# A graph layer in chunks of edges: each chunk is finished directly behind its own products

## The diff under test

The finish of chunk c moves from step c+1 to the end of step c, on the three engines at once. TensorE does `sum_nodes(c)` and `project(c)` behind `multiply(c)`, ahead of the turns of chunk c+1. ScalarE does `take_nodes(c)` and `average(c)` behind `take_rows(c)`. VectorE does `invert(c)` and `add_x(c)` behind the dots of chunk c+1, but ahead of the compare and mask of chunk c+1. The calls behind the last step fall away. The instructions are the same ones, and so are the buffers.

```diff
 # VectorE
                 def step(c, g, s):
                     compare(c)
                     mask(c, g, s)
                     minima(c)
-                    if has(c, 1):
-                        invert(c - 1)
-                        add_x(c - 1, *before(g, s))
                     if isinstance(c, int) and c == 1:
                         check_spans()
                     if not isinstance(c, int) or c + 1 < C:
                         dots(c + 1, g + 1 if s == SLOTS - 1 else g, (s + 1) % SLOTS)
+                    invert(c)
+                    add_x(c, g, s)
                     dve.wait_ge(carry_min_ready, c + 1)
...
-                invert(C - 1)
-                add_x(C - 1, TURNS - 1, SLOTS - 1)
 # TensorE
                 def step(c, g, s):
                     turn_mask(c)
-                    if has(c, 1):
-                        sum_nodes(c - 1)
                     turn_spread(c)
                     turn_weights(c)
-                    if has(c, 1):
-                        project(c - 1)
                     turn_pick(c)
                     multiply(c, g, s)
+                    sum_nodes(c)
+                    project(c)
...
-                sum_nodes(C - 1)
-                project(C - 1)
 # ScalarE
                 def step(c, g, s):
                     weigh(c)
-                    if has(c, 1):
-                        take_nodes(c - 1)
                     place_weights(c)
                     pick_slots(c)
                     place_pick(c)
-                    if has(c, 1):
-                        average(c - 1, (s - 1) % SLOTS)
                     take_rows(c)
+                    take_nodes(c)
+                    average(c, s)
...
-                take_nodes(C - 1)
-                average(C - 1, SLOTS - 1)
```

More of the change, by code:

```diff
@@ L556, in add_x @@
                                             ALU.add).then_inc(added, 1)
-                def before(g, s):
-                    return (g - 1 if s == 0 else g), (s - 1) % SLOTS
                 def step(c, g, s):
```

## The computation

```python
h  = x_normed @ Wn.T + bn                    # x_normed = relu(layernorm(x))
e  = edge_attr @ We.T + be
a  = leaky_relu(((h[src] + e) * attn).sum(-1), 0.01)
m  = segment_max(a, dst)
a  = exp(a - m[dst])
a  = a / (segment_sum(a, dst)[dst] + 1e-16)
out = x + relu(segment_sum(h[src] * a, dst))
```

## Baseline

| what | us |
|---|---|
| median of 3 runs (2115.47 to 2116.82) | 2115.47 |
| the profiled execution's own time | 2118.5 |
| its span | 2116.7 |
| busy: GpSimd (POOL) / TensorE (PE) / VectorE (DVE) / ScalarE (ACT) | 1548.9 / 1210.0 / 690.1 / 252.1 |
| chain of work that ended last: GpSimd / issue | 71% / 24% of the span |
| mean granted clock of TensorE | 0.783 |
| timeline: last indirect DMA on GpSimd ends | 2094.52 |
| timeline: rows of the last chunk (10 tiles) have landed, VectorE goes on | 2096.46 |
| timeline: compare of the last chunk (lines 503 to 509 on VectorE) | 2093.01 to 2093.68 |

### One profiled run, no edit

How to read it: one execution, slowest core, us unless ns; L and a number is a source line. 1 busy time by engine, 2 the same in 40 slices (tenths; PEclk the granted TensorE clock), 3 DMA queues, 4 the chain that set the end, 5 groups by cost and what they waited for, 6 DMA issues and landing times.

```text
span 2116.7 us, 22399 instructions
## 1 busy us (share of the span) xinstructions
PE 1210.0 (57%) x4856; PEld 968.4 (46%) x4856; DVE 690.1 (33%) x4648; ACT 252.1 (12%) x779; POOL 1548.9 (73%) x1630
## 2 busy tenths in 40 slices
PE   0256656656656656656656556656656656556656
PEld 0145445445445445545445445445445445445445
DVE  8353323323323323323323223323323323223222
ACT  5001101101101101101111101101101111111111
POOL 0677777777777777777777777777777777777774
PEclk9977877877877877877877877877877877877778
DMA  9456556556556556556556556556556556556552
GB/s 329 145 145 180 162 157 180 161 157 180 161 157 180 161 158 180 161 158 180 161 157 181 160 156 179 161 157 180 162 157 181 161 158 180 160 159 180 159 148 77
DMA packets 323571, 352.72 MB, mean 167 GB/s; under 512 B 45281, under 2 KB 269666, under 8 KB 323554
## 3 DMA queue, kind: packets, MB, share of 16 engines
q0 software_dynamic: 77376, 213.04, 36.1%
q1 hardware_dynamic: 245026, 133.03, 22.4%
q10 hardware_dynamic: 1152, 6.47, 0.8%
HBM read 337.09 MB, written 15.32 MB: 166 GB/s over the span
## 4 chain that ended last, share of the span: by engine, by line
POOL 71%; issue 24%; DVE 2%; PE 1%; DMA 1%; POOLq 0%; ACT 0%; SPq 0%; ACTq 0%
POOL rows L377 71%; DVE rows L408 1%; DVE stats L388 1%; PE t_rows L629 1%; DMA rows<-in_x 0%; PE t_out L648 0%; DVE mean_var L392 0%; POOLq L270 0%; ACT t_sb L692 0%; DMA row_table<-t_sb 0%; DMA rows<-row_table,src_idx 0%; POOLq L105 0%; PE t_nodes L639 0%; PE t_rows L627 0%; POOLq L113 0%
## 5 line engine op out<-in xcount | busy, mean ns | idle before, releaser
L377 POOL DMA_INDIRECT rows<-row_table,src_idx x1612 | 1544.3, 958 | 544.8 <-issue 544.8
L629 PE MATMUL t_rows<-rows,weights 128*128 128x257 f32 x3224 | 720.8, 381 | 0.0
L629 PEld LDWEIGHTS t_rows<-rows,weights 128*128 128x128 f32 x3224 | 620.1, 192 | 94.5
L602 PE MATMUL t_mask<-ident,masked 128*128 128x128 f32 x90 | 42.6, 473 | 883.5 <-DVE masked L522 883.5
L602 PEld LDWEIGHTS t_mask<-ident,masked 128*128 128x128 f32 x90 | 16.4, 182 | 918.6 <-DVE masked L522 843.9
L497 DVE CUSTOM_DVE_ANT_0 attr<-attr,v_bc 128x128 f32<-128x128 f32 x1612 | 350.7, 281 | 0.0
L516 DVE TENSOR_TENSOR score_sum<-attr_dot,rows 128x18 f32<-128x18 f32 x90 | 17.3, 192 | 974.7 <-DMA rows<-row_table,src_idx 974.7
L648 PE MATMUL t_out<-finish_w,node_sums 128*96 128x257 f32 x540 | 241.6, 615 | 8.2 <-ACT node_sums L741 0.8
L648 PEld LDWEIGHTS t_out<-finish_w,node_sums 128*96 128x96 f32 x540 | 133.1, 267 | 93.7 <-ACT node_sums L741 43.9
L705 ACT ACTIVATE weights_t<-t_mask,row_min 128x128 f32<-128x128 f32 x90 | 33.1, 368 | 867.6 <-DVE row_min L530 867.6
L497 DVE DVE_READ_ACCUMULATOR2_ANT attr_dot<- 128x1 f32 x1612 | 121.8, 76 | 0.0
(11 more groups left out here) (90 smaller groups left out, 648.3 us busy)
## 6 DMA issues: line engine op xcount, KB each, us to landing
attr<-in_edge_attr SPq DMA_DIRECT2D x178, 576.0 KB, 6.1
rows<-row_table,src_idx POOLq DMA_INDIRECT x1612
x_here<-in_x SPq DMA_DIRECT2D x90, 96.0 KB
out<-gained SPq DMA_DIRECT2D x90, 96.0 KB
row_table<-t_sb ACTq DMA_DIRECT2D x6, 903.0 KB, 5.1
rows<-in_x SPq DMA_DIRECT2D x6, 896.0 KB, 12.1
src_idx<-in_src_slots SPq DMA_DIRECT2D x90, 9.0 KB
last_i<-in_tile_last SPq DMA_DIRECT2D x1, 810.0 KB, 12.1
```

Of the source, the lines that this page charges most:

```text
L377: pool.indirect_dma_start(rows[:, s, j, :], None, table, bass.IndirectOffsetOnAxis(ap=src_idx[:, s, j:j + 1], axis=0)).then_inc(rows_in[s] ...
L602: pe.transpose(t_mask[:, 0:P], masked[:], ident[:]).then_inc(mask_turned, 1)
L629: mm = pe.matmul(t_rows[:], weights[:, j * P:(j + 1) * P], rows[:, s, j, 0:D + 1], start=(j == t and not has(c, 1)), stop=(j == TILES - 1))
```

## Expected

GpSimd's 1612 indirect DMAs of 0.958 us were taken to bound the kernel. Last products 3.4 to 5.4 us later, up to 3 more by the clock, were summed as 2115.5 + 5.2 = about 2120.7 us, range 2117.8 to 2124.0.

## Timing with the edit

Change in run time: +0.44%.

The kernel after takes 2123.95 us (2122.83 to 2125.86), the kernel before 2115.44 us (2112.55 to 2116.82), medians of six runs each: ratio 1.0044, 95% interval 1.0031 to 1.0057. It is slower by 0.44%. The two medians by themselves differ by 8.5 us, a ratio of 1.0040; against the last three runs of the kernel before (median 2114.54 us) the difference is 9.4 us, and this is what the ratio fits. So the loss is 8.5 to 9.4 us. The profiled execution took 2125.86 us, its span is 2124.0 us.

A forecast was written before the change was run, and what follows sets the result against it.

The forecast's parts named there:

- the end behind GpSimd's last gather: Behind the last gathers: the only place where the change was to count, for a loss of 5.2 us.
- The order: Last boundary: finish, compare, mask and turns take 9.2 us before the last products, which begin 3.4 to 5.4 us later.
- Chunk 88: Its products begin about 2 us sooner but meet TensorE's slow clock; they were to be done 0.3 to 2.3 us earlier.
- The clock: TensorE between chunk 88's products and the last ones: up to 3 us more if its clock falls in the sparse stretch.
- The rival that the clock stays high: Last boundary: clock stays high over shorter pauses, end loses 2 to 3.4 us, time 2118.5 us; chance 0.31 (within 0.2%).
- The pace: All 90 chunks: the other engines need some 20 us per chunk, within GpSimd's 22.6 us, so its pace is kept.

## Looking back

### Why the prediction was partly wrong

It said slower, and the kernel is slower; it named the place, the end behind GpSimd's last gather, and the place was right. The size was too small: 2120.7 us forecast, 2123.95 measured, a ratio of 1.0044 against a forecast of 1.0025.

The main cause is the last boundary, between chunk 88 and the last chunk (89). The last chunk's mask and turns used to run while chunk 88 was being finished (merge, projection, scaling, add of x); now they wait until that finish is done, with nothing behind them to hide it. With only this one finish of 90 moved into the new order the kernel took 2121.11 us against 2114.07 us; with only this one moved back, and all others in the new order, it took 2116.52 us. So about 7 us are made there and some 2 elsewhere, which together fits the loss of 8.5 to 9.4 us. In the traces of before and after, the end is longer by 7.0 us: 5.3 us from the end of chunk 88's products to the start of the last ones (8.70 us instead of 3.40, of which 0.3 is the clock and the rest the order), and 2.6 us of clock in the last products, less 0.9 us by which chunk 88's products end sooner behind the last gather.

Point by point:

- The order: the prediction put finish, compare, mask and turns at 9.2 us from chunk 88's products to the last ones, where it had been 3.4. Right: 8.70 us, of which 4.80 pass until the add of x ends.
- Chunk 88: its products were to start about 2 us earlier but to meet the slow clock, for a gain of 0.3 to 2.3 us. Right in this pair of traces: they start at 2087.73 instead of 2089.63 and take 10.35 us instead of 9.05, and measured from the last gather the gain is 0.86 us. How much of it is the order's is open, for this stage varies: 5.11 and 4.44 us in two traces with chunk 87 finished in the old order, 3.87 to 4.80 us in four with the new one.
- The clock: "up to 3 us more if TensorE's clock falls". This is the first step that failed, by size. The prediction had 3.4 to 5.4 us without the clock and summed to 5.2, so the sum holds at most 1.8 us of this term, and it may hold none. The clock fell, and the term came nearly whole. TensorE did nothing for 2.63 us and then waited twice more for 0.6 to 0.7 us; the granted clock went from 1.00 to 0.50 and came back near 2112; the last products took 7.58 us instead of 4.98. With extra matmuls in those pauses the clock stayed at 1.00, they took 4.99 us, and the kernel 2120.94 us. The rival that the clock stays high had 2 to 3.4 us of loss at the end and 2118.5 us; that run shows it was too low as well, since the end alone is 4.2 us longer there than before.
- The pace: the 90 chunks were to keep GpSimd's pace, a cost of nothing. This is the second step that failed, by about 2 us of 2094. With the last boundary in the old order and all else new, the kernel still took 2116.52 us against 2114.07 (ratio 1.0011, 1.0002 to 1.0021). The chunks do fit in GpSimd's 22.6 us, and its gathers never wait for another engine; what lengthened the run is not shown. One likely part is that VectorE's work stretches the gathers that it runs beside: the moved finish puts the compare together with the add of x under one gather (81 gathers, 4.9 us in sum; no such group before). With the compare put back behind the dots the kernel took 2114.87 us against 2114.70. That is a hint, not proof: the other groups changed as well, the intervals overlap, and the sums over all gathers differ by 3 to 4 us between single traces of the same order.

On the clock the Trainium skill says ("TensorE: Matmul & The Clock Gate", Part 1: The HAM clock gate) that the halved rate is the array's default and that activity releases it. This trace agrees, with 0.50 from 2106 to 2112 behind the sparse stretch and 0.99 to 1.00 from there on, while the products ran.

### What to carry to other kernels

Where the bounding engine runs far ahead, a reordering inside a step changes little in the middle (some 2 us in 2094 here) and is paid in full behind that engine's last instruction (7 us here): draw the last two steps by themselves, and ask what used to overlap there. Finishing a step "right behind" its products takes the finish out of the next step's waits; on the last step nothing else covers it, so that one boundary can keep the interleaved order. In this kernel even that, at 2116.52 us, gained nothing over the order before. And when a chain gets pauses on TensorE, put the price of the halved clock into the sum, not only into the range.

### What the runs showed of the hardware

GpSimd's gathers take longer beside VectorE's work. In the chunks it is 0.01 to 0.03 us a gather under the dots or the compare, 0.05 to 0.07 us under the compare together with the add of x, and at most 0.003 us where VectorE is idle; at the start it is plain. Timeline of the kernel before, at VectorE's long operations on 128x1620 elements:

```profile
112.31 0.95 POOL L377 DMA_INDIRECT rows<-row_table,src_idx  x1 [0.30 <-issue]
112.97 1.83 DVE L475 TENSOR_TENSOR dst_i<-last_i,first 128x1620 f32<-128x1620 f32 x1
113.57 3.81 POOL L377 DMA_INDIRECT rows<-row_table,src_idx  x1 [0.30 <-issue]
114.72 1.83 DVE L476 TENSOR_TENSOR edge_tmp<-first,last_i 128x1620 f32<-128x1620 f32 x1
```

A gather of 0.95 us took 3.81 us there; it ended 0.8 us behind the second of the two operations. In the kernel after the gather at this place took 2.13 us, and the first 54 gathers 73.8 us instead of 75.0:

```profile
109.65 1.84 DVE L475 TENSOR_TENSOR dst_i<-last_i,first 128x1620 f32<-128x1620 f32 x1
110.17 2.13 POOL L377 DMA_INDIRECT rows<-row_table,src_idx  x1 [0.30 <-issue]
```

It is no chance of one run: all four traces with the new order in the early chunks have 73.8 us, the two with the old order 75.0 and 75.4. So the new order gains 1.2 to 1.6 us here, which hides a part of what it loses in the pace behind; why it gains is open. The Trainium skill ("SBUF — State Buffer", Who interferes with whom) says that a VectorE instruction with two inputs in SBUF contends with a GpSimd instruction that reads SBUF. The stretched gathers agree with that; which port is meant no run here separates.
